# Reordering the first graph convolution and moving a normalization to another engine

## The diff under test

The first layer becomes (A x) W: A times x is made beside the transpose of x, both are copied to SBUF, and two weight products over 512 columns sum in one bank. The inner layer comes out transposed with its features on the partitions, so ScalarE adds b1 as a bias per partition and applies relu, and the second layer's products use it directly. The products that built the corrected constant go from the setup; c2 is half of b2. The second norm's output is made on VectorE with the mean and the inverse deviation, and GpSimd no longer makes a shift for it. PSUM banks are dealt out anew.

```diff
 # GpSimd
-                    scale_and_shift("a2", s2, n2)
+                    inverse_deviation("a2", s2, n2)
...
-                    scale_and_shift("a1", s1, n1)
+                    inverse_deviation("a1", s1, n1)
+                    shift_by_mean("a1", s1, n1)
 # VectorE
-                si, ni = group_at(j, s, 0)
-                if exists(si, ni):
-                    dve.wait_ge(*at("a_x_half", si, ni))
-                    dve.wait_ge(*at("a_h1_psum", si, ni))
-                    V.tensor_tensor(squares(wide(si, 11)), squares(loop_bank(si)), over_groups(neg_b1), ALU.max).then_inc(rises("a_h1", si), 1)
...
                     wide_stats("a2", s2, n2, squares(wide(s2, 0)))
+                so, no = group_at(j, s, -2)
+                if exists(so, no):
+                    dve.wait_ge(*at("a2_rstd", so, no))
+                    k = of_norm("a2", so)
+                    for b in range(WIDE):
+                        last = V.tensor_scalar(squares(wide(so, 6))[:, b, :], squares(wide(so, 0))[:, b, :], moments[:, k, b, 0:1], rstd[:, k, b:b + 1],
+                                               ALU.subtract, ALU.mult)
+                    last.then_inc(rises("a_x1n", so), 1)
 # ScalarE, in its new order
                     normalized("a1", sx, nx, squares(wide(sx, 14)), squares(wide(sx, 2)), "a_xn")
...
-                    A.copy(wide(si, 4), columns_bank).then_inc(rises("a_h1t", si), 1)
-                    normalized("a2", so, no, squares(wide(so, 0)), squares(wide(so, 6)), "a_x1n")
-                    A.copy(wide(su, 6), neigh_bank(su)).then_inc(rises("a_u1", su), 1)
+                    A.copy(wide(si, 6), neigh_bank(si)).then_inc(rises("a_u2", si), 1)
+                    A.activation(wide(su, 4), h1_bank, ACT.Relu, bias=col_b[:, 0:1]).then_inc(rises("a_h1", su), 1)
+                    A.copy(states[:, 1:, bass.ds(b0, WIDE)].rearrange("p n b -> p b n"), squares(x1n_bank)).then_inc(rises("a_x1t", so), 1)
                     A.copy(wide(sx, 4), columns_bank).then_inc(rises("a_xt", sx), 1)
+                    A.copy(wide(sx, 6), ax_bank).then_inc(rises("a_ax", sx), 1)
 # TensorE, in its new order
-                    transposes(columns_bank, squares(wide(si, 11)), rises("a_h1t_psum", si))
-                    loop_and_neigh(su, "L0_gnn_w1_loop", "L0_gnn_w1_neigh", "a_u1_psum")
...
+                    for b in range(WIDE):
+                        T.matmul(squares(out_bank(si))[:, b, :], squares(wide(si, 4))[:, b, :], W["L0_gnn_w2_loop"][:], start=(b == 0), stop=False,
+                                 skip_group_check=True)
+                        last = T.matmul(squares(neigh_bank(si))[:, b, :], squares(wide(si, 4))[:, b, :], W["L0_gnn_w2_neigh"][:], start=(b == 0),
+                                        stop=True, skip_group_check=True)
+                    last.then_inc(rises("a_u2_psum", si), 1)
...
+                    pe.wait_ge(*at("a_ax", su, nu))
+                    T.matmul(h1_bank, W["L0_gnn_w1_loop"][:], wide(su, 4), start=True, stop=False)
+                    T.matmul(h1_bank, W["L0_gnn_w1_neigh"][:], wide(su, 6), start=False, stop=True).then_inc(rises("a_h1_psum", su), 1)
...
+                    transposes(x1n_bank, squares(wide(so, 6)), sem("a_x1t_psum", so))
...
+                    transposes(columns_bank, squares(wide(sx, 2)), rises("a_xt_psum", sx))
+                    by_square(ax_bank, squares(wide(sx, 2)), adj_t[:]).then_inc(rises("a_ax_psum", sx), 1)
...
-                    neighbours(si, "a_h2_psum")
+                    T.matmul(out_bank(si), adj_t[:], wide(si, 6), start=False, stop=True, skip_group_check=True).then_inc(rises("a_h2_psum", si), 1)
```

More of the change, by code:

```diff
@@ L91, in build @@
         SHARED = {
-            "a_psum": ("a_xt_psum", "a_u1_psum", "a_h1_psum", "a_h1t_psum", "a_u2_psum", "a_h2_psum"),
+            "a_psum": ("a_xt_psum", "a_ax_psum", "a_h1_psum", "a_u2_psum", "a_h2_psum"),
             "a_norm1": ("a1_stats", "a1_moments"),
-            "a_dve": ("a_x_half", "a_h1", "a_h2", "a_x1", "a2_stats", "a2_moments"),
-            "a_act": ("a_xn", "a_xt", "a_u1", "a_h1t", "a_u2"),
-            "a_out": ("a_x1n", "a_x1t"),
+            "a_dve": ("a_x_half", "a_h2", "a_x1", "a2_stats", "a2_moments", "a_x1n"),
+            "a_act": ("a_xn", "a_xt", "a_ax", "a_h1", "a_u2"),
+            "a_out": ("a_x1t",),
             "a_pool1": ("a1_var", "a1_rstd", "a1_neg_mean", "a1_shift", "a_x_bias"),
-            "a_pool2": ("a2_var", "a2_rstd", "a2_neg_mean", "a2_shift"),
+            "a_pool2": ("a2_var", "a2_rstd"),
             "r_cells": ("r_hc", "r_ic", "r_cell", "r_state"),
@@ L163, in wide, with out_bank @@
             return lane(s, k, 2)
-        def loop_bank(s):
-            return psum[:, s, :]
+        def out_bank(s):
+            return psum[:, s % 2, :]
         def neigh_bank(s):
-            return psum[:, LANES + s % 2, :]
-        columns_bank, out_bank = psum[:, 6, :], psum[:, 7, :]
+            return psum[:, 2 + s % 2, :]
+        ax_bank, h1_bank, columns_bank, x1n_bank = (psum[:, k, :] for k in range(4, 8))
         def group_at(j, s, ahead):
@@ L269, in build @@
         shifts = sb("shifts", [P, 2 * LANES, WIDE])
-        neg_b1, c2, neg_c2, b1_rows = (down_w[:, 1, k, :] for k in range(4))
-        b2_rows, b1_cols, b1_adj = (down_w[:, 2, k, :] for k in range(3))
+        b2_rows, c2, neg_c2 = (down_w[:, 1, k, :] for k in range(3))
         neg_top = sb("neg_top", [P, HEADS, WIDE])
@@ L327, in _ @@
             sp.dma_start(col_b[:, 0:1], t["L0_gnn_b1"].unsqueeze(1)).then_inc(sem("l0_loaded"), 16)
-            sp.dma_start(b1_rows, t["L0_gnn_b1"].partition_broadcast(P)).then_inc(sem("l0_loaded"), 16)
             sp.dma_start(b2_rows, t["L0_gnn_b2"].partition_broadcast(P)).then_inc(sem("l0_loaded"), 16)
@@ L483, in _, with inverse_deviation @@
             nc.gpsimd.tensor_copy(ident_h[:], ident[:]).then_inc(sem("ident"), 1)
-            def scale_and_shift(tag, s, n):
+            def inverse_deviation(tag, s, n):
                 k = of_norm(tag, s)
@@ L491, in scale_and_shift, with shift_by_mean @@
                 nc.gpsimd.tensor_tensor(rstd[:, k, :], rstd[:, k, :], half_neg[:], ALU.pow).then_inc(rises(tag + "_rstd", s), 1)
+            def shift_by_mean(tag, s, n):
+                k = of_norm(tag, s)
                 nc.gpsimd.tensor_tensor(shifts[:, k, :], zeros[:], moments[:, k, :, 0], ALU.subtract).then_inc(rises(tag + "_neg_mean", s), 1)
@@ L509, in wide_group @@
                     if isinstance(j, int) and j < 1:
-                        pool.wait_ge(sem("b2_half"), 2)
+                        pool.wait_ge(sem("b2_half"), 1)
                     nc.gpsimd.tensor_tensor(squares(wide(sx, 11)), squares(wide(sx, 14)),
@@ L652, in wide_group @@
                     dve.wait_ge(*at("a_h2_psum", s2, n2))
-                    V.tensor_tensor(squares(wide(s2, 11)), squares(loop_bank(s2)), over_groups(neg_c2), ALU.max).then_inc(rises("a_h2", s2), 1)
+                    dve.wait_ge(*at("a_x_half", s2, n2))
+                    V.tensor_tensor(squares(wide(s2, 11)), squares(out_bank(s2)), over_groups(neg_c2), ALU.max).then_inc(rises("a_h2", s2), 1)
                     dve.wait_ge(*at("a_h2", s2, n2))
@@ L670, in wide_group @@
                     dve.wait_ge(sem("x1_stored", sx), 16 * nx - 15)
-                    if not (isinstance(nx, int) and nx < 2):
-                        dve.wait_ge(*at("a_x1n", sx, nx - 1))
                     V.scalar_tensor_tensor(wide(sx, 0), wide(sx, 2), 0.5, wide(sx, 11), ALU.mult, ALU.add).then_inc(rises("a_x_half", sx), 1)
@@ L680, in _ @@
             wide_group(-1, 2)
-            dve.wait_ge(sem("l0_loaded"), 16 * 7)
+            dve.wait_ge(sem("l0_loaded"), 16 * 6)
             for name in ("L0_gnn_w2_loop", "L0_gnn_w2_neigh"):
                 V.tensor_scalar(W[name][:], W[name][:], 0.5, None, ALU.mult)
[L684 to L691, removed]
+            V.tensor_scalar(c2, b2_rows, 0.5, None, ALU.mult)
+            V.tensor_scalar(neg_c2, b2_rows, -0.5, None, ALU.mult).then_inc(sem("b2_half"), 1)
             wide_group(-1, 3)
@@ L739, in _ @@
                 wide_group(AJ - 1, s)
-            wide_group(AJ, 0)
+            for s in range(2):
+                wide_group(AJ, s)
             dve.wait_ge(sem("gates_loaded"), 16 * 9)
@@ L1098, in _ @@
                 act.dma_start(gate_b[:, k:k + 1], t["L0_ffn_b_" + name].unsqueeze(1)).then_inc(sem("gates_loaded"), 16)
-            act.wait_ge(sem("l0_loaded"), 16 * 7)
+            act.wait_ge(sem("l0_loaded"), 16 * 6)
             def normalized(tag, s, n, src, dst, done):
@@ L1113, in wide_group @@
                 if exists(si, ni):
-                    act.wait_ge(*at("a_h1t_psum", si, ni))
-                    A.copy(wide(si, 4), columns_bank).then_inc(rises("a_h1t", si), 1)
+                    act.wait_ge(*at("a_u2_psum", si, ni))
+                    A.copy(wide(si, 6), neigh_bank(si)).then_inc(rises("a_u2", si), 1)
+                su, nu = group_at(j, s, 1)
```

(37 more changed lines are left out.)

## What the kernel has to compute

```python
def _graph_conv(x, adj, w_loop, w_neigh, b):
    loop = jnp.einsum('bnd,dh->bnh', x, w_loop)
    neigh = jnp.einsum('nm,bmh->bnh', adj, jnp.einsum('bnd,dh->bnh', x, w_neigh))
    return loop + neigh + b
h = jax.nn.relu(_graph_conv(x, adj, w1_loop, w1_neigh, b1))
h = jax.nn.relu(_graph_conv(h, adj, w2_loop, w2_neigh, b2))
return (x + h) * 0.5
...
x = x + _L0_gnn_ref(_layernorm(x, axis=-1), adj, ...)
x = x + _L0_ffn_ref(_layernorm(x, axis=-1), ...)     # a recurrence over the nodes
x = x + _L1_gnn_ref(_layernorm(x, axis=-1), adj, adj, ...)
x = x + _L1_ffn_ref(_layernorm(x, axis=-1), ...)     # a mixture of experts
```

## Baseline

| | |
|---|---|
| median of three runs | 2236.0 us |
| the profiled execution | 2237.7 us, span 2235.9 us, mean granted TensorE clock 0.952 |
| busy over the whole span | PE 1910.2, DVE 1368.7, ACT 1305.9, POOL 1036.0 us |
| 100 to 200 us: busy of 100 us | PE 92.56, DVE 68.53, ACT 82.60, POOL 60.55 us; clock 1.00 |
| 200 to 300 us: busy of 100 us | PE 82.81, DVE 55.54, ACT 68.39, POOL 41.18 us; clock 0.93 |
| the sum with x (L655), 32 times | first at 40.7 us, last at 269.5 us |

### One profiled run, no edit

How to read it: one execution, slowest core, us unless ns; L and a number is a source line. 1 busy time by engine, 2 the same in 40 slices (tenths; PEclk the granted TensorE clock), 3 DMA queues, 4 the chain that set the end, 5 groups by cost and what they waited for, 6 DMA issues and landing times. The chain is left out here.

```text
span 2235.9 us, 46066 instructions
## 1 busy us (share of the span) xinstructions
PE 1910.2 (85%) x14120; PEld 1441.6 (64%) x14152; DVE 1368.7 (61%) x5815; ACT 1305.9 (58%) x3185; POOL 1036.0 (46%) x1554
## 2 busy tenths in 40 slices
PE   5999876666669999999999999999499999999960
PEld 4777644444347777777777777777367777777750
DVE  4666545555548887878787878887434444444436
ACT  3888744444447767777776767777244444444420
POOL 4565411111114665555555656565445555555540
PEclk9999999999879999999999999999799999999985
DMA  2222150000000111111111111111322222222269
GB/s 63 66 75 66 50 128 0 0 0 0 0 1 25 40 41 40 40 32 40 31 39 41 40 41 36 37 35 33 77 69 69 73 76 69 68 73 76 70 249 396
DMA packets 124143, 134.45 MB, mean 60 GB/s; under 512 B 19392, under 2 KB 101696, under 8 KB 119872
## 3 DMA queue, kind: packets, MB, share of 16 engines
q1 hardware_dynamic: 103152, 94.65, 13.9%
q0 software_dynamic: 17408, 36.21, 4.9%
q10 hardware_dynamic: 3408, 1.48, 0.3%
HBM read 68.51 MB, written 63.77 MB: 59 GB/s over the span
## 5 line engine op out<-in xcount | busy, mean ns | idle before, releaser
L609 POOL DMA_INDIRECT routed_out<-room,row_token x288 | 286.4, 994 | 77.1 <-issue 64.1
L556 POOL DMA_INDIRECT routed_rows<-routed,row_idx x256 | 254.5, 994 | 64.5 <-issue 61.4
L1603 PEld LDWEIGHTS psum<-room 128*128 128x128 f32 x2304 | 265.7, 192 | 17.2 <-issue 17.2
L1603 PE MATMUL psum<-room 128*128 128x128 f32 x2304 | 268.8, 275 | 0.0
L1597 PE MATMUL psum<-room 128*128 128x512 f32 x576 | 254.0, 594 | 0.0
L1273 PE MATMUL psum<-ident,room 128*128 128x128 f32 x1408 | 198.7, 280 | 48.6 <-ACT room L1105 20.4
L1264 ACT ACTIVATE room<-psum,room 128x512 f32<-128x512 f32 x288 | 198.0, 688 | 53.7 <-PE psum L1597 53.7
L1372 PEld LDWEIGHTS psum<-room,gate_v 128*128 128x128 f32 x768 | 102.6, 202 | 188.9 <-DVE room L763 187.0
L1070 DVE TENSOR_TENSOR room<-psum,room 128x512 f32<-128x512 f32 x72 | 49.8, 692 | 285.1 <-PE psum L1603 285.1
L498 POOL TENSOR_TENSOR starts<-ones 128x1 f32<-128x1 f32 x104 | 21.3, 205 | 419.8 <-DVE routed L856 243.1
L1372 PE MATMUL psum<-room,gate_v 128*128 128x128 f32 x768 | 125.8, 303 | 103.5 <-DVE room L763 103.5
(11 more groups left out here) (245 smaller groups left out, 4513.2 us busy)
## 6 DMA issues: line engine op xcount, KB each, us to landing
routed<-routed_rows SPq DMA_DIRECT2D x72, 264.0 KB, 3.0
room<-routed_out SPq DMA_DIRECT2D x16, 1024.0 KB, 17.9
room<-in_x SPq DMA_DIRECT2D x32, 256.0 KB, 3.0
x_scratch<-room SPq DMA_DIRECT2D x32, 256.0 KB, 3.0
room<-x_scratch SPq DMA_DIRECT2D x32, 256.0 KB, 2.9
y_scratch<-room SPq DMA_DIRECT2D x32, 256.0 KB, 2.3
states<-y_scratch SPq DMA_DIRECT2D x8, 1024.0 KB, 13.1
out<-states SPq DMA_DIRECT2D x8, 1024.0 KB, 16.1
```

Source lines behind the costliest of these rows:

```text
L556: pool.indirect_dma_start(routed_dram, bass.IndirectOffsetOnAxis(ap=row_idx[:, s % SLOTS, b, k:k + 1], axis=0), routed[:, s % SLOTS, b, :] ...
L609: pool.indirect_dma_start(parts_dram, bass.IndirectOffsetOnAxis(ap=row_token[:, s, a:a + 1], axis=0), squares(tile(s, 11))[:, a, :], None) ...
L1603: last = T.matmul(squares(bank(s, 1))[:, a, :], squares(tile(s, 12 + c))[:, a, :], tile(s, 6)[:, c * P:(c + 1) * P], start=(a == 0 and c = ...
```

## Timing with the edit

Change in run time: -1.0%.

The changed kernel takes 2213.0 us (2209.8 to 2215.0), the kernel before 2235.6 us: ratio 0.9898, 95% interval 0.9881 to 0.9915, 22.6 us less. The profiled execution took 2211.9 us, with a span of 2210.1 us.

The account below looks back on a forecast made before the run. A two-round loop through VectorE, GpSimd, ScalarE and TensorE was taken as the limit. Saving 0.75 to 0.95 us in each of 32 rounds, 24 to 30 us, plus one or two from setup, gave 2209 us, range 2197 to 2223.

Parts of the forecast that it names:

- a loop over two rounds: First stage: VectorE, GpSimd, ScalarE's normalization, a copy and TensorE close every second round, 15.3 us, or 7.7 a round.
- TensorE's own pace: First stage: TensorE's instruction work alone, 6.5 us a round before the change, said not to set the round.
- TensorE's leg: TensorE's part of the two-round loop, forecast to fall from 4.49 to about 2.25 us.
- one copy: Copy of the transposed inner layer, 0.52 us, which TensorE awaits; forecast to drop out of the two-round loop.
- TensorE's floor: First stage: forecast to fall only by the inner layer's transposes, 6.5 to about 6.1 us, a close second limit.
- the new length of that loop: Two-round loop after the change: 5.97 + 3.15 + 1.65 + 2.25 = 13.0 us, up to 13.4 with new handovers.
- VectorE's leg: Second layer's output to the moments, 5.12 us; forecast to gain 0.85 us of scalings, making 5.97 us.
- the place of the scalings: Second norm's four scalings on VectorE, counted as 0.85 us more in VectorE's leg of the two-round loop.
- the size of the scalings: Second norm's four scalings of 128 columns on VectorE, priced at 0.21 us each, 0.85 us together.
- the strongest way to a slower kernel: Scalings on VectorE take 1.65 us, GpSimd's leg becomes 5.5 us, loop 16.1 us, kernel about 2250 us; slower: chance 0.04.
- GpSimd's leg: GpSimd's part of the two-round loop, 3.55 us; forecast to lose an estimated 0.4 us, leaving 3.15 us.
- one or two from the setup: Ahead of the rounds: the shorter setup was forecast to save one or two us.

## Looking back

### Why the total was right, and the limit was not the one named

**The main cause.** The kernel became 22.6 us faster (2235.6 to 2213.0) because the new convolution, with the engine order and setup that go with it, gains about twice that, and the norm moved to VectorE gives about half of it back. With the new convolution and the norm left on ScalarE the kernel took 2187.9 us, 50.6 us less than the kernel before on the same chip (2238.4 us). With only the norm moved, in the old kernel, it took 2245.5 us, 7.1 us more. The 25 us between 2187.9 and 2213.0 are the price of the move beside the new convolution (1.3% by the two ratios, 0.9772 and 0.9898; the two times are of different sessions). The rounds (each finishes one group of four batches) say the same: 7.38 us before, 6.00 with the convolution alone, 6.91 with both; 0.91 x 31 = 28 us.

**Right: the convolution takes time out of a loop that TensorE waited on.** The prediction read a loop over two rounds through VectorE's statistics, GpSimd, ScalarE's normalization and TensorE, 7.7 us a round by its legs, above TensorE's own pace of 6.5 us. It said that the new form shortens TensorE's leg and drops one copy, and that TensorE's floor falls only to about 6.1 us. With the norm on ScalarE the round came to 6.00 us, TensorE was busy in all of the 100 us from 100 to 200 us, and its transposes waited for nothing, where they had waited 12.9 us between 60 and 220 us in the kernel before. That is the floor; ScalarE had no room left either, busy for 99.28 of the 100 us. The old loop was read too long: its legs add up to 15.3 us, on a pass slower than the mean, as two rounds took 2 x 7.38 = 14.8 us. The forecast gain took the measured round of 7.44 us for the time before and a sum of legs for the time after.

**Right: the new length of that loop.** It was put at 13.0 to 13.4 us for two rounds. In the changed kernel its legs are 6.25 us on VectorE (204.93 to 211.18), 2.84 on GpSimd (to 214.02), 1.65 on ScalarE, and 2.50 on TensorE from the x transposes at 216.50 to the next clamp: 13.2 us. Two errors cancel in that sum: VectorE's leg was 0.28 us longer than forecast and GpSimd's 0.31 us shorter (TensorE's was 0.25 us longer). With the wait for the scalings taken out of the way the round was 6.64 us.

**Wrong: that this loop would be the limit.** The step that failed is the place of the scalings. They were counted as 0.85 us more in VectorE's leg of the two-round loop. They also feed transposes that stand ahead of the x transposes in TensorE's queue, and so close a loop of one single round: clamp, sum, statistics, scalings, transposes, A x, neighbour product, and the next clamp, 6.94 us in the trace. ScalarE's normalization was done 0.83 us before it was taken up (at 215.67, its transposes begun at 216.50). With those transposes put at the end of TensorE's round, TensorE waited for ScalarE instead of VectorE, and the round fell from 6.91 to 6.64 us. The kernel took 2211.4 us, 0.2% less by the ratios, a difference within the noise. In its profiled execution the granted clock was 0.51 from 30 to 36 us, and the first sum came 3.9 us later, nearly half of the 8.4 us that the rounds saved.

**Wrong: the size of the scalings.** They were priced at 0.21 us each, 0.85 us for four, from scalings of a weight matrix by a constant. Alone they take 0.33 us, four of them 1.10 us; in the changed kernel four take 1.89 us, because one of them waits about until GpSimd's 1.27 us addition of the bias ends. With that addition removed the longest one fell from 1297 to 346 ns, the round from 6.91 to 6.25 us, and the kernel took 2196.5 us. The Trainium skill, "SBUF — State Buffer", section "Who interferes with whom", states that VectorE and GpSimd share a pair of SBUF ports as an exclusive lock, and that when a tensor_scalar runs in a two-port mode, whichever of the two engines issued first keeps the pair for its whole instruction and blocks the other. The trace agrees on the wait: the addition ends at 215.21 us and the blocked scaling at 215.30, 1.00 us after it started; in which mode the scaling ran is not shown.

**Wrong: the strongest way to a slower kernel.** It named the right culprit, scalings of 1.65 us on VectorE, but had them hold up GpSimd until its leg was 5.5 us. GpSimd's leg was 2.84 us; it was VectorE that waited.

**How the total came out near: in part by luck.** 24 to 30 us were forecast from the rounds and one or two from the setup, 2209 us in all. The rounds gave less, 0.47 us each, 14.5 us in 31 rounds; the first sum came 4.1 us earlier, at 36.6 instead of 40.7 us, part of it with the clock (granted 0.74 from 30 to 36 us before, 1.00 after). Together they are about the 18.5 us by which the recurrence (the block behind the stage) starts earlier. The other 7.3 us of the 25.8 us between the two spans lie behind it, in code that did not change; over six profiles that rest lies anywhere from 1944.8 to 1952.1 us, so no effect is read from it.

### What to carry to other kernels

Moving work off a busy engine is judged by the loops that it joins, not by the busy shares: ScalarE was busy for 99 of 100 us with the norm on it and still let TensorE run without a wait, while VectorE, with time to spare, put it in the way. When an operation changes engines, follow its result to the consumer's queue and ask what stands behind it there, since an in-order engine makes one late input everybody's wait. A change made of two parts should be timed as two.

### What the runs showed of the hardware

- One of VectorE's scalings of 128 columns from SBUF to SBUF took 328 to 346 ns with GpSimd's 512-column addition gone, and up to 1297 ns beside it.
- GpSimd's instructions are longer beside VectorE in places too: its power over four columns, 1.02 us as a rule, took 1.56 us where it began together with VectorE's sum of two SBUF tensors. No run took that sum away, so the cause is not shown. From the changed kernel's timeline:

```profile
198.33 0.69 DVE L654 TENSOR_TENSOR room<-room 128x512 f32<-128x512 f32 x1
198.33 1.56 POOL L489 TENSOR_TENSOR rstd<-rstd,half_neg 128x4 f32<-128x4 f32 x1
```

- The granted clock in the first groups of the stage, 30 to 36 us, was 1.00 in two of the kernels with the new convolution and 0.50 and 0.51 in the other two. The first sum came at 36.6 and 37.1 us in the first two, and at 39.8 and 40.5 us in the others.
